# Mixing of per-sample weights: two steps of four row groups by 128 columns instead of four steps of two by four

**Profile.** The page is one execution under the profiler, slowest core; times in us unless marked ns, Lnnn a source line. Parts: engine busy times, 40 slices in busy tenths (PEclk is TensorE's granted clock), DMA queues, the critical chain, the costliest instruction groups (busy, mean ns, idle before and its releaser), DMA issues.

```text
span 112.5 us, 3126 instructions
## 1 busy us (share of the span) xinstructions
PE 107.0 (95%) x905; PEld 73.6 (65%) x905; DVE 75.1 (67%) x230; ACT 49.9 (44%) x97; POOL 17.7 (16%) x90
## 2 busy tenths in 40 slices
PE   5999999999999999999999999899999999999980
PEld 4434444343896687677989999799999423455450
DVE  1465689999756968955645676767675457868651
ACT  4230422225483544464474767646642532633540
POOL 4000000004340220220222222222200131311000
PEclk9999999999999999999999999999999999999999
DMA  3899999991899997555998499999999999999211
GB/s 86 297 360 422 415 422 422 420 416 79 262 417 420 246 244 241 149 163 143 207 257 311 140 292 363 398 235 180 289 397 401 396 403 402 402 395 360 65 47 47
DMA packets 15024, 32.64 MB, mean 290 GB/s; under 512 B 1920, under 2 KB 7072, under 8 KB 15008
## 3 DMA queue, kind: packets, MB, share of 16 engines
q1 hardware_dynamic: 15008, 32.46, 86.4%
HBM read 29.83 MB, written 2.62 MB: 288 GB/s over the span
## 4 chain that ended last, share of the span: by engine, by line
PE 93%; ACT 2%; DVE 1%; issue 1%
PE pg L902 16%; PE py L917 15%; PE pu L908 14%; PE pg L1025 7%; PE py L881 6%; PE pg L871 6%; PE pu L874 5%; PE pm L943 4%; PE py L1049 3%; PE pu L838 3%; PE pu L1038 2%; PE pg L842 2%; PE py L849 2%; PE pm L1011 2%; PE pm L954 2%; PE py L845 2%
## 5 line engine op out<-in xcount | busy, mean ns | idle before, releaser
L439 ACT COPY wt<-expert_sb 128x512 f32 x36 | 21.7, 618 | 12.0 <-PE pu L908 7.2
L396 POOL COPY xg<-x 128x32 f32 x72 | 12.3, 215 | 66.3 <-PE pu L908 40.9
L902 PEld LDWEIGHTS pg<-xg,wt 128*128 128x128 f32 x144 | 17.6, 192 | 5.5 <-issue 5.5
L902 PE MATMUL pg<-xg,wt 128*128 128x128 f32 x144 | 19.7, 280 | 0.5 <-issue 0.5
L708 DVE TENSOR_TENSOR hb<-pu,gl 128x512 f32<-128x512 f32 x18 | 12.4, 692 | 10.4 <-PE pu L908 6.5
L917 PE MATMUL py<-hb,wt 128*128 128x128 f32 x144 | 19.2, 276 | 0.0
L908 PE MATMUL pu<-xg,wt 128*128 128x128 f32 x144 | 19.0, 275 | 0.0
L725 DVE SCALAR_TENSOR_TENSOR x<-py,wslot,x 128x32 f32 x72 | 13.1, 245 | 7.2 <-PE py L917 6.0
L917 PEld LDWEIGHTS py<-hb,wt 128*128 128x128 f32 x144 | 17.5, 192 | 0.2
L908 PEld LDWEIGHTS pu<-xg,wt 128*128 128x128 f32 x144 | 17.5, 192 | 0.0
L452 ACT ACTIVATE gl<-pg 128x512 f32<-128x512 f32 x18 | 10.7, 597 | 10.6 <-PE pg L902 10.4
(11 more groups left out here) (154 smaller groups left out, 114.3 us busy)
## 6 DMA issues: line engine op xcount, KB each, us to landing
expert_sb<-expert_dram SPq DMA_DIRECT2D x8, 768.0 KB, 12.8
arena<-l3w_dram SPq DMA_DIRECT2D x16, 384.0 KB, 7.7
expert_sb<-l3w_dram SPq DMA_DIRECT2D x12, 384.0 KB, 11.8
arena<-expert_dram SPq DMA_DIRECT2D x4, 768.0 KB, 7.5
b<-l3b_dram SPq DMA_DIRECT2D x32, 80.0 KB, 3.2
mix_dram<-arena SPq DMA_DIRECT2D x16, 128.0 KB, 4.1
wmix<-mix_dram SPq DMA_DIRECT2D x4, 512.0 KB, 8.5
more_w<-l3w_dram SPq DMA_DIRECT2D x3, 384.0 KB, 9.7
```

What stands on the lines that cost most here:

```text
L396: nc.gpsimd.tensor_copy(xg[u][:, j * S:(j + 1) * S], x1[:, ds(offs[u * GB + j], S)]).then_inc(xg_ready[u], 1)
L439: return nc.scalar.copy(wt[u][:, lo:lo + I1], exw[:, ds(e, 1), lo:lo + I1].rearrange("p o n -> p (o n)"))
L902: last = mm(pg[u][:, c * TT:(c + 1) * TT], wt[u][:, c * P:(c + 1) * P], xg[u][:], start=True, stop=True)
```

**Old kernel.**

- median of 3 runs: 114.91 us (114.37 to 114.99)
- profiled execution, own time: 114.33 us
- its span in the trace: 112.5 us
- PE busy: 107.0 us (95%)
- DVE busy: 75.1 us (67%)
- ACT busy: 49.9 us (44%)
- TensorE clock granted: full in all slices
- DMA moved: 32.64 MB, mean 290 GB/s

**Reference program.**

```python
x = x + L0(x)   # a dense layer and a low-rank one weighted by cond_8
x = x + L1(x)   # top-2 of 8 experts by cond_8, and one shared expert:
#   (gelu(x @ gate) * (x @ up)) @ down, 128 -> 512 -> 128
# L2: x + _L2_cond_ref(x, cond_8, weight, mask, bias)
masked_w = weight * mask[None, :, :]                 # 8 x 128 x 128
w_bot = jnp.einsum('bg,got->bot', y, masked_w)       # one 128 x 128 matrix for each of 32 samples
return jnp.einsum('bnt,bot->bno', x, w_bot) + bias
# L3: one of 8 experts by argmax of cond_8:
#   silu(x @ up + bu) * (x @ gate + bg), then @ down + bd, 128 -> 256 -> 128
```

**Patch.** The mixing becomes two steps, at tiles 3 and 6 rather than at tiles 0 to 3. A step makes four products of 32 x 128 weights by 512 columns, one on each row group, into four banks: both py and both pm. The order of the tiles' work around a step is changed on TensorE, VectorE and ScalarE, since py holds the tiles' sums otherwise. The layout of the masked weights is such that each step yields half of the rows of all matrices; the half is written in four transfers of 256 KB (before: eight of 128 KB for each half) and read back on its own. The loose blocks go one pair later, their addition two pairs later. On SyncE the second quarter of the last layer's weights, into the memory of the planes' half, is issued ahead of the first quarter, which waits for the loose blocks.

```diff
-MIX_AT = (0, 1, 2, 3)
-LOOSE = 2
-LOOSE_ADD = 4
+MIX_AT = (3, 6)
+LOOSE = 3
+LOOSE_ADD = 6
...
-            def write_planes(pair_of_r):
-
-                sp.wait_ge(plane_ready, 4 * (pair_of_r + 1))
-                for r in range(2 * pair_of_r, 2 * pair_of_r + 2):
-                    for j in range(GB):
-                        t = r * S + j * TS
-                        sp.dma_start(mix_d[:, t:t + TS, :].rearrange("b t o -> b (t o)"),
-                                     planes[j * B:(j + 1) * B, r * QW:(r + 1) * QW]).then_inc(mix_out, 16)
-
-            def read_planes(pair_of_r):
-                sp.wait_ge(mix_out, 16 * 2 * GB * (pair_of_r + 1))
-                for r in range(2 * pair_of_r, 2 * pair_of_r + 2):
+            def write_planes(n):
+
+                sp.wait_ge(plane_ready, GB * (n + 1))
+                for j in range(GB):
+                    sp.dma_start(mix_d.rearrange("b (n r j t) o -> b n r j (t o)", n=2, r=GB, j=GB)[:, n, :, j, :],
+                                 planes[j * B:(j + 1) * B, :].rearrange("p (r n c) -> p n r c", r=GB, n=2)[:, n]
+                                 ).then_inc(mix_out[n], 16)
+
+            def read_planes(n):
+                sp.wait_ge(mix_out[n], 16 * GB)
+                for r in range(2 * n, 2 * n + 2):
...
-            write_planes(0)
-            load_biases(2, experts3(2))
-            read_planes(0)
-            write_planes(1)
-            load_biases(3, experts3(3))
+            for n in range(2):
+                write_planes(n)
+                load_biases(n + 2, experts3(n + 2))
+                read_planes(n)
+            sp.wait_ge(mix_done, 2 * GB)
+            load_weights(range(B // 4, B // 2), experts3(1))
             e = experts3(0)
             sp.wait_ge(yl_done, 1)
             load_weights(range(B // 4), e)
-            read_planes(1)
-            sp.wait_ge(mix_done, 2 * GB)
-            load_weights(range(B // 4, B // 2), experts3(1))
...
-            def keep_planes(n):
-
-                dve.wait_ge(in_wide, 16)
-                dve.wait_ge(mix_done, 2 * n + 2)
-                for rr in range(2):
-                    r, half = n // 2 * 2 + rr, n % 2
-                    V.scalar_tensor_tensor(planes[:, r * QW + half * 512:r * QW + (half + 1) * 512], diag,
-                                           diag_at[:, 2 * r + half:2 * r + half + 1], pm[rr][:],
-                                           ALU.is_equal, ALU.add).then_inc(plane_ready, 1)
+            def keep_plane(k, r):
+
+                n = MIX_AT.index(k)
+                bank_ = (py[(k - 1) % 2], py[k % 2], pm[0], pm[1])[r]
+                if r == 0:
+                    dve.wait_ge(in_wide, 16)
+                dve.wait_ge(mix_done, GB * n + r + 1)
+                V.scalar_tensor_tensor(planes[:, r * QW + n * 512:r * QW + (n + 1) * 512], diag,
+                                       diag_at[:, 2 * r + n:2 * r + n + 1], bank_[:],
+                                       ALU.is_equal, ALU.add).then_inc(plane_ready, 1)
...
-                add_blocks(0, i, r[0:GB])
-                if i < LAST1:
+                if 2 * i + 1 in MIX_AT:
+                    keep_plane(2 * i + 1, 0)
+                    keep_plane(2 * i + 1, 1)
                     copy_gate(1, i + 1, r[2 * GB])
-                    if 2 * i in MIX_AT:
-                        keep_planes(MIX_AT.index(2 * i))
...
+                    keep_plane(2 * i + 1, 2)
+                    add_blocks(0, i, r[0:GB])
                     mult(0, i + 1)
-                add_blocks(1, i, r[GB:2 * GB])
-                if i < LAST1 - 1:
+                else:
+                    add_blocks(0, i, r[0:GB])
+                    if i < LAST1:
+                        copy_gate(1, i + 1, r[2 * GB])
+                        if 2 * i in MIX_AT:
+                            keep_plane(2 * i, 3)
+                        mult(0, i + 1)
+                if 2 * i + 2 in MIX_AT:
+                    keep_plane(2 * i + 2, 0)
+                    keep_plane(2 * i + 2, 1)
                     copy_gate(0, i + 2, r[2 * GB + 1])
+                    keep_plane(2 * i + 2, 2)
+                    add_blocks(1, i, r[GB:2 * GB])
+                else:
+                    add_blocks(1, i, r[GB:2 * GB])
+                    if i < LAST1 - 1:
+                        copy_gate(0, i + 2, r[2 * GB + 1])
                 if 2 * i + 1 in MIX_AT:
-                    keep_planes(MIX_AT.index(2 * i + 1))
+                    keep_plane(2 * i + 1, 3)
...
-            def mix(n):
-
+            def mix(k):
+
+                n = MIX_AT.index(k)
                 if n == 0:
...
                 else:
-                    pe.wait_ge(plane_ready, 2 * n)
-                for j in range(GB):
-                    for rr in range(2):
-                        r, half = n // 2 * 2 + rr, n % 2
-                        rows = slice(r * S, (r + 1) * S)
-                        last = mm(pm[rr][j * B:(j + 1) * B, :], cond_mix[rows, j * B:(j + 1) * B],
-                                  lm[rows, half * 512:(half + 1) * 512], start=True, stop=True)
-                        if j == GB - 1:
-                            last.then_inc(mix_done, 1)
+                    pe.wait_ge(plane_ready, GB * n)
+                for tile in (k - 3, k - 2):
+                    pe.wait_ge(y_added[tile % 2], (tile // 2 + 1) * GB)
+                for r, bank_ in enumerate((py[(k - 1) % 2], py[k % 2], pm[0], pm[1])):
+                    rows = slice(r * S, (r + 1) * S)
+                    mm(bank_[:], cond_mix[rows, :], lm[rows, n * 512:(n + 1) * 512], start=True, stop=True
+                       ).then_inc(mix_done, 1)
...
             for i in range(LAST1):
-                gate_up(1, i)
+                if 2 * i not in MIX_AT:
+                    gate_up(1, i)
                 if i == 0:
                     slot_weights()
-                down(0, i)
-                if 2 * i in MIX_AT:
-                    mix(MIX_AT.index(2 * i))
+                if 2 * i + 1 in MIX_AT:
+                    mix(2 * i + 1)
+                    gate_up(0, i + 1)
+                    pe.wait_ge(plane_ready, GB * MIX_AT.index(2 * i + 1) + 1)
+                    down(0, i)
+                    pe.wait_ge(plane_ready, GB * MIX_AT.index(2 * i + 1) + 2)
+                    down(1, i)
+                elif 2 * i + 2 in MIX_AT:
+                    down(0, i)
+                    gate_up(0, i + 1)
+                    mix(2 * i + 2)
+                    gate_up(1, i + 1)
+                    pe.wait_ge(plane_ready, GB * MIX_AT.index(2 * i + 2) + 1)
+                    down(1, i)
+                else:
+                    if 2 * i in MIX_AT:
+                        pe.wait_ge(plane_ready, GB * MIX_AT.index(2 * i) + 2)
+                    down(0, i)
+                    if i == LOOSE + 1:
+                        loose_turn()
+                    if i == LOOSE + 2:
+                        loose_turn_back()
+                    gate_up(0, i + 1)
+                    down(1, i)
                 if i == LOOSE:
                     loose_gate_up()
                 if i == LOOSE + 1:
                     loose_down()
...
-        return np.ascontiguousarray(w.transpose(2, 0, 1).reshape(GB, GB, TS, E, D).transpose(0, 3, 1, 2, 4)
+        return np.ascontiguousarray(w.transpose(2, 0, 1).reshape(2, GB, GB, TS // 2, E, D).transpose(1, 4, 2, 0, 3, 5)
...
```

More of the change, by code:

```diff
@@ L245, in build @@
         masked, mix_done, plane_ready, in_mix = sem("masked"), sem("mix_done"), sem("plane_ready"), sem("in_mix")
-        mix_out = sem("mix_out")
+        mix_out = [sem("mix_out0"), sem("mix_out1")]
         xg_ready, wg_ready, wu_ready, wd_ready = pair("xg_ready"), pair("wg_ready"), pair("wu_ready"), pair("wd_ready")
@@ L454, in step @@
             def step(i, e):
-                gelu(0, i)
+                if i == LOOSE + 2:
+                    act.wait_ge(yl_done, 1)
+                    nc.scalar.copy(yl, pm[1][:, 0:P]).then_inc(yl_ready, 1)
+                if 2 * i - 1 not in MIX_AT:
+                    gelu(0, i)
+                if i == LOOSE + 1:
+                    act.wait_ge(gl_done, 1)
+                    nc.scalar.activation(gll, pm[0][:], ACT.Gelu_apprx_tanh).then_inc(gll_ready, 1)
+                copy_up(0, i + 1, e[1])
+                if 2 * i in MIX_AT:
+                    gelu(1, i)
+                copy_down(1, i, e[0])
+                if 2 * i not in MIX_AT:
+                    gelu(1, i)
+                copy_up(1, i + 1, e[2])
+                if 2 * i + 1 in MIX_AT:
+                    gelu(0, i + 1)
+                copy_down(0, i + 1, e[1])
                 if i == LOOSE + 1:
@@ L460, in step @@
                     nc.scalar.copy(htl, pm[0][:]).then_inc(htl_ready, 1)
[L461 to L471, removed]
             def next_three(i):
@@ L750, in _ @@
                     dve.load(even_odd[1 - i % 2], row(i + 1))
-                add_blocks(0, i, r[0:GB])
-                if i < LAST1:
```

(33 more changed lines are left out.)

**After the run.** Change in run time: +2.2%.

The changed kernel took 117.91 us (117.0 to 119.94) against 114.95 us for the kernel before: a ratio of 1.0215, 95% interval 1.0153 to 1.0277. It is slower, and outside the predicted range on the other side. The profiled execution took 117.0 us with a span of 115.2 us; PE is busy for 104.9 us of it (91%; before 107.0 us, 95%).

A forecast was written before the change was run, and what follows sets the result against it. The prediction took TensorE, without idle time where the change acts, to bound the kernel: 114.9 - 2.4 (mixing) + 0.6 (wait ahead of the second step) = 113.1 us, range 112.3 to 114.6, with no wait expected from transfers.

The forecast's parts named there:

- The mixing term: Mixing steps on TensorE: four of 1.22 us become two of 1.25 us, 2.4 us off the path.
- The way to slower: Mixing steps: row groups don't run side by side, a step costs 3.4 us, end at 117.3 us; slower had chance 0.10.
- The coupling term: Ahead of the second mixing step: TensorE waits 0.6 us (0.2 to 1.2) for VectorE's work since the first step.
- some 2 us of slack: Last stage's weights: loads nearly back to back until about 104 us, last up-gate group starts at 105.95.
- I expect no wait from this: Last-layer weights: first quarter's release moves about 5 us, but the other quarter goes first and slow stretches fill; no wait.
- The order of the transfers: SyncE's queue: the other quarter of the weights goes ahead of the first, whose release moves about 5 us; no wait.

**Why the prediction was wrong.**

**The main cause.** The change saves 2.65 us of TensorE's work, and gives back more by waiting 5.3 us in the last layer for its weights, since the whole chain of transfers starts 5.4 us later and its last weights land 3.3 us later. The planes are the mixed matrices on their way through DRAM. SyncE issues in the order of its program: planes out, biases, planes in, planes out, biases, planes in, weights. It starts when four planes are kept, at 40.65 us before and at 46.04 after, and the weights' start moves from 63.93 to 69.44. From 77.8 us on the queue is full at about 400 GB/s until 106.6 us, the last weights land at 108.0 us instead of 104.7, and the last group of products starts at 108.50 instead of 105.88. With half the columns of 28 of the 32 weight transfers left out, and the planes just as late, the kernel took 112.93 us, 0.9827 of the time before (0.9738 to 0.9916). With the two mixing steps one pair of tiles earlier and all transfers whole, it took 114.29 us, 0.9845 of before (0.9764 to 0.9926). The new order of the transfers alone, on the kernel before, took 114.73 us and cost nothing.

**The mixing term was right.** I had said that a step's four products, one on each row group, would run side by side at 1.05 us a step, and that two steps for four save 2.4 us. A step took 1.07 us and the group behind it 0.20 us more than others, as before, so the steps account for 2.3 us. The third layer's first product started 2.65 us earlier than before (85.94 against 88.59); that includes 0.5 us in which TensorE had stood still before at 72.2 us and no longer did, and in this execution the routed products began 0.4 us later (29.32 against 28.91). The Trainium skill, "TensorEngine Tiling (Array Packing)", Tiling Modes, lists 32x128 as four tiles, and tiles as able to run their products in parallel. This trace agrees: a product of 512 columns took 0.86 us on the full array, and the four products of a step took 1.07 us together. The way to slower that I had named, serial row groups with the end at 117.3 us, did not happen; that the measured time lies near it is chance. (The 117.3 us left out the 0.6 us that the sum has for coupling.)

**The coupling term was mis-sized: 0 instead of 0.6 us.** I had expected the second step to wait for VectorE, which has as much to do between the steps as TensorE. There was no wait: TensorE's 9.2 us between the steps were enough. VectorE's eviction of a step's fourth bank stood late in the changed kernel, behind other work; with that eviction moved up, right behind the third, the second step did wait, for 1.0 us, but not because VectorE had too much to do. VectorE stood idle for 1.68 us ahead of the additions that the step waits for, while a load of table values into its registers took 2.14 us instead of 0.85 us. The load began at 45.23 us, as the planes went out (their transfers were issued from 42.61 to 45.53 us). In the changed kernel one load took 2.52 us, at 59.76 us, as the second half of the planes went out. Not every load beside such transfers was long (one at 53.63 us took 0.86), and why some are, no run shows. My sum had no term for it.

**The failing step: the transfers, "some 2 us of slack", "I expect no wait from this".** Two things in it were wrong. First, I took the start of the transfers for unchanged and looked only at their end and at the release of the first quarter of the weights. The diff and the old trace had what was needed: SyncE waits for four planes; before, these were kept in two pairs behind the steps at 34.1 and 38.0 us, the last at 40.6, and in the new program the fourth comes behind an addition, a product, another addition and a gate copy. The timeline of VectorE in the changed kernel:

```profile
40.13 1.41 DVE L695 SCALAR_TENSOR_TENSOR arena<-wide_sb,py 128x512 f32<-128x512 f32 x2 [0.37 <-PE pm L963]
41.46 0.42 DVE L705 COPY wt<-expert_sb 128x512 f32 x1
41.79 0.74 DVE L695 SCALAR_TENSOR_TENSOR arena<-wide_sb,pm 128x512 f32<-128x512 f32 x1
43.06 0.73 DVE L729 SCALAR_TENSOR_TENSOR x<-py,wslot,x 128x32 f32 x4 [0.53 <-PE py L936]
43.71 0.68 DVE L712 TENSOR_TENSOR hb<-pu,gl 128x512 f32<-128x512 f32 x1
44.30 0.72 DVE L729 SCALAR_TENSOR_TENSOR x<-py,wslot,x 128x32 f32 x4
44.94 0.41 DVE L705 COPY wt<-expert_sb 128x512 f32 x1
45.27 0.74 DVE L695 SCALAR_TENSOR_TENSOR arena<-wide_sb,pm 128x512 f32<-128x512 f32 x1
```

Three planes are kept by 42.5 us, the fourth at 46.0; the eviction itself takes 0.74 us. Of the 5.4 us of delay, 2.8 us are thus the place of the fourth eviction. With the eviction moved up, the planes went out at 42.61 us, in an execution that was 0.6 us ahead before the step, and TensorE's waits on weights fell to 1.2 us. The four executions of that kernel scatter from 113.86 to 117.19 us, so the waits show this better than the times. Of the remaining 2.6 us, 0.4 us are that later begin, and the rest is the step's place and the larger step.

Second, the slack was 0.7 us and not 2. The end of the transfers in the kernel before, in 40 slices of 0.25 us from 100 us on:

```profile
GB/s 381 369 381 430 406 393 414 381 381 393 395 373 402 324 273 264 139 86 139 78 209 76 8 8 0 0 0 0 225 37 0 0 0 0 0 166 97 0 0 0
```

The full rate ends at 103.25 us, but the last packet of the weights ends at 104.7. Where the last group of products waits for it, it starts 0.5 us behind that packet (108.0 and 108.50 us in the changed kernel). So before, it could have started at 105.2 and did at 105.88. The saving of 2.65 us alone is more than this slack: by this estimate, with the transfers exactly as before, TensorE would have waited 2 us, and the gain would have been 0.7 us. In the changed kernel the last packet comes 3.3 us later, and the sum comes out: 3.3 of delay and 2.65 of saving, less 0.7 of slack, are the 5.3 us of waits, and the last group starts 2.6 us later.

**The order of the transfers was judged rightly in sign.** I had said that the second quarter of the weights, issued ahead of the first, makes up for the later release of the first. On the kernel before, the new order alone gave 0.9954 (0.9918 to 0.999); the changed kernel with the old order took 120.38 us, 1.0408 of before (1.0339 to 1.0477). It helps by ending the slow read of the planes before the weights begin. The weights' issue starts 5.5 us later in the changed kernel and their last packet comes only 3.3 us later, but it could not make up for the whole of a chain that starts late.

**What the waits do to the clock.** In an execution of 115.92 us of the changed kernel with three of the weight transfers moved ahead of the first planes, TensorE was busy for 0.60 of the 2 us from 92 to 94, waiting for weights, and the granted clock then went from the full 2.4 GHz to 1.2 GHz, although the engine was busy again (stretch, PE, PEld, DVE, ACT and POOL busy, granted clock, DMA share, GB/s):

```profile
92.00:94.00 2.00, 0.60 (x8) 0.29 (x12) 0.71 (x2) 0.57 (x2) 0.46 (x1) 1.00 1.03 401
94.00:96.00 2.00, 2.00 (x23) 0.83 (x15) 1.19 (x3) 0.74 (x3) 0.46 (x1) 0.66 1.05 407
96.00:98.00 2.00, 2.00 (x24) 0.98 (x20) 0.79 (x2) 0.10 (x1) 0.00 (x0) 0.50 1.02 396
98.00:100.00 2.00, 2.00 (x38) 1.03 (x31) 1.02 (x5) 0.96 (x3) 0.45 (x1) 0.99 1.03 402
```

The Trainium skill, "TensorE: Matmul & The Clock Gate", Part 1, says that the array's clock is halved when the engine has been idle. This trace agrees in the level and in the order of events, though the engine was not wholly idle; and the waits didn't always bring the fall. In the profiled execution of the changed kernel TensorE was busy for 1.09, 1.36, 0.90 and 0.52 of the 2 us from 90, 92, 102 and 106, and the clock stayed at 1.00 up to 112 us. The changed kernel's executions of 117.0, 117.5 and 118.32 us had a mean granted clock of 0.998, 0.983 and 0.978. The profiled one, at 0.998, shows that the loss is there without the clock; in the others a fall probably adds to it.

**What stays open.** How much of the remaining 2.2 us of delay is the step at tile 3 rather than tiles 0 and 1, and how much the four evictions instead of two pairs, was not taken apart. Whether an earlier step with the fourth bank kept at once would remove the last 1.2 to 1.6 us of wait wasn't tried. Nor was it shown why a table load of VectorE takes 2 us at times.

**What to carry to other kernels.**

When compute on the critical path is merged into fewer, larger steps, find what is issued when a step's last result is there, and follow that queue in its program order to the end: here one eviction placed 2.8 us late held back 12.6 MB of weights. An engine with idle time can still set the start of a transfer chain, and the slack to compare with is the one at the end of that chain, from the landing of the last bytes and not from the end of the full rate. What the change saves on the other engines comes off that slack first. A queue that has an empty stretch early and is full at the end is the place to look first: three transfers moved into the empty 4 us brought the last weights 2.1 us earlier, and the last group started 1.7 us earlier.

**What the runs showed of the hardware.**

Reading the planes back, in rows of 512 bytes that lie 64 KB apart in DRAM, is slow and delays all that stands behind it in the queue. The transfers of the kernel before from 61 to 81 us, in 40 slices of 0.5 us:

```profile
GB/s 158 168 162 179 190 174 10 31 92 283 418 424 393 270 375 412 393 387 344 406 381 393 430 387 412 324 165 179 182 180 176 175 178 180 179 242 171 214 301 363
```

From 74 us on, the rate falls from about 400 to between 165 and 182 GB/s for 4.5 us, with the transfer engines' busy share full, and the weights issued from 72.17 wait behind it. The read is 1.05 MB, 5.8 us at 180 GB/s. At 400 GB/s the same bytes would take 2.6 us, so by this estimate a read in the midst of the weights costs them about 3 us. Whether the short rows or their distance makes it slow, no run shows.
